# Four expert blocks in flight and an own table of places for the last chain

## What was changed

The two products of an expert block share one bank, half each, so that four blocks are in flight where two were; down follows four blocks later, not three. The first two blocks go up ahead of the last step of the first part. The last chain has a table of its own that spreads its pieces over places 2 to 65, several at one place where they follow each other on different engines, with gaps elsewhere; the end of the third chain is spread over places 0 to 44. GpSimd takes over the scaling that makes the residual's norm (with an inverse root of its own, after the one that the chain needs) and the mixer's residual; ScalarE takes over the skip product. The router does its top two on the logits and divides once. The sum over experts of the last chunk moves from GpSimd to one reduction on VectorE. In the table of the other chains some places move forward by two to four.

```diff
-LAG = 3
+LAG = 4
+UPS = 4
...
+THIRD_TAIL = dict(
+    copy_p1=0, values=1, divide=1, turn_y=4, copy_y=4, project=6, add_attention=8, rsqrt_3=8, residual=9, scale_twice=15,
+    turn_tokens=17, tokens_high=17, tokens_low=18, router=20, logits=20, first=24, second=27, router_exp=42, gates=44)
...
+LAST = dict(
+    last_layer=2, h_tokens=2, rsqrt_0=2, h_residual=3, x_rsqrt_0=3, normalise_0=5, x_norm_0=5, turn_0=6, scale_0=6,
+    mixer_in=7, copy_xc=7, convolve=7, silu_z=8, silu_xc=9, skip=9, turn_xc=10, copy_tok=10, running_sums=11, gate_y=11,
+    mixer_out=13, add_mixer=13, square_1=13, rsqrt_1=13, add_x=14, normalise_1=17, turn_1=18, scale_1=18, fc1_a=19,
+    gelu_a=19, fc1_b=22, gelu_b=22, fc2=25, add_mlp=25, square_2=25, rsqrt_2=25, x_rsqrt_2=26, normalise_2=29,
+    x_norm_2=29, turn_2=30, scale_2=30, qk_0=31, rotate_0=31, qk_1=33, rotate_1=33, fold=35, keys_a=35, keys_b=35,
+    make_values=37, copy_values=37, scores_0=38, mask_0=38, shift_0=39, scores_1=40, mask_1=40, shift_1=41, exp_0=42,
+    exp_1=42, copy_p0=43, probs_0=44, probs_1=47, copy_p1=47, values=48, divide=48, turn_y=50, copy_y=50, project=51,
+    add_attention=51, rsqrt_3=51, residual=52, scale_twice=54, turn_tokens=56, tokens_high=56, tokens_low=57,
+    router=59, logits=59, router_exp=61, first=61, second=63, gates=65)
...
@@ -135,7 +153,12 @@
     return out
 
 
-WHEN = (places_from(5), places_beside_gx(49), places_from(90), places_from(REST + 4))
+def into_tail(base, tail):
+
+    return {**places_from(base), **{name: REST + at for name, at in tail.items()}}
+
+
+WHEN = (places_from(5), places_beside_gx(49), into_tail(90, THIRD_TAIL), into_tail(0, LAST))
 
 
...
-    return 4 + n % 2 if n < 4 else RING[(n - 4) % 3]
+    return 4 + n % 2 if n < 6 else RING[(n - 6) % 3]
...
-        act_h = buf_g[:, NHB * CT:(NHB + 2) * CT].rearrange("p (b n) -> p b n", b=2)
         eo = buf_1[:, 0:CHUNK * NE * C].rearrange("p (t n) -> p t n", t=CHUNK)
+        act_h = buf_1[:, CHUNK * NE * C:CHUNK * NE * C + UPS * CT].rearrange("p (b n) -> p b n", b=UPS)
         ps = ctx.enter_context(nc.psum_tensor("ps", [P, 8, 512], F32))
...
+                        pe.wait_ge(wl_ready, 2 * PIECES)
+                        for k in range(UPS // 2):
+                            up(k)
...
                     pe.wait_ge(f_ready[g % LANES], g // LANES + 1)
-                for bank, hi, lo, done, free in ((0, w1_h, w1_l, e1_summed, silu_ready),
-                                                 (2, w3_h, w3_l, e3_summed, hh_ready)):
-                    if k >= 2:
-                        pe.wait_ge(free, k - 1)
-                    o = ps[0:rows, bank + k % 2, 0:CT]
-                    part = slice(b * P, b * P + rows)
-                    tokens = f_r[:, c * CT:(c + 1) * CT]
+                if k >= UPS:
+
+                    pe.wait_ge(hh_ready, k - UPS + 1)
+                part = slice(b * P, b * P + rows)
+                tokens = f_r[:, c * CT:(c + 1) * CT]
+                for n, (hi, lo) in enumerate(((w1_h, w1_l), (w3_h, w3_l))):
+                    o = ps[0:rows, k % UPS, n * CT:(n + 1) * CT]
                     pe.matmul(o, hi[:, part], tokens, start=True, stop=False)
-                    pe.matmul(o, lo[:, part], tokens, start=False, stop=True).then_inc(done, 1)
+                    mm = pe.matmul(o, lo[:, part], tokens, start=False, stop=True)
+                mm.then_inc(e_summed, 1)
...
-            pe.wait_ge(wl_ready, 2 * PIECES)
             done = 0
             for j in range(MOE_BLOCKS + LAG):
-                if j < MOE_BLOCKS:
+                if UPS // 2 <= j < MOE_BLOCKS:
...
 
             def silu(k):
                 rows = block_of_hidden(k % NHB)[0]
-                act.wait_ge(e1_summed, k + 1)
-                if k >= 2:
-                    act.wait_ge(hh_ready, k - 1)
-                act.activation(act_h[0:rows, k % 2, :], ps[0:rows, k % 2, 0:CT], ACT.Silu).then_inc(silu_ready, 1)
+                act.wait_ge(e_summed, k + 1)
+                act.activation(act_h[0:rows, k % UPS, :], ps[0:rows, k % UPS, 0:CT], ACT.Silu).then_inc(silu_ready, 1)
...
-            def rsqrt(g, n, eps, then=None):
+            def inverse_root(g, norm, scale, eps):
 
                 rows = tiles_of(g)
-                pool.wait_ge(squared[g % LANES], 4 * (g // LANES) + n + 1)
-                if then is not None:
-                    link(pool.tensor_scalar(row_v[:, 1, rows], row_s[:, rows], (1.0 + then) / C, eps * then,
-                                            ALU.mult, ALU.add))
-                link(pool.tensor_scalar(row_v[:, 0, rows], row_s[:, rows], 1.0 / C, eps, ALU.mult, ALU.add))
-                norms = 1 if then is None else 2
-                e, y, t = row_v[:, 0:norms, rows], row_t[:, 0, 0:norms, rows], row_t[:, 1, 0:norms, rows]
-                link(pool.tensor_tensor(y, e, exponent[:, 0:norms, rows], ALU.pow))
+                e, y, t = row_v[:, norm, rows], row_t[:, 0, norm, rows], row_t[:, 1, norm, rows]
+                link(pool.tensor_scalar(e, row_s[:, rows], scale, eps, ALU.mult, ALU.add))
+                link(pool.tensor_tensor(y, e, exponent[:, norm, rows], ALU.pow))
                 link(pool.tensor_tensor(t, y, y, ALU.mult))
                 link(pool.tensor_tensor(t, t, e, ALU.mult))
                 link(pool.tensor_scalar(t, t, -0.5, 1.5, ALU.mult, ALU.add))
-                pool.tensor_tensor(t, t, y, ALU.mult).then_inc(scaled[g % LANES], 1)
+                return pool.tensor_tensor(t, t, y, ALU.mult)
+
+            def rsqrt(g, n, eps, then=None):
+
+                pool.wait_ge(squared[g % LANES], 4 * (g // LANES) + n + 1)
+                if then is None:
+                    a = inverse_root(g, 0, 1.0 / C, eps)
+                else:
+                    a = inverse_root(g, 1, (1.0 + then) / C, eps * then)
+                a.then_inc(scaled[g % LANES], 1)
+
+            def x_norm(g):
+
+                rows = tiles_of(g)
+                pool.tensor_tensor(x_tok[:, rows, :], d_tok[:, rows, :],
+                                   row_t[:, 1, 0, rows].rearrange("p (a o) -> p a o", o=1).to_broadcast([P, GT, C]),
+                                   ALU.mult).then_inc(x_ready[g % LANES], 1)
+
+            def add_x(g):
+                pool.wait_ge(squared[g % LANES], 4 * (g // LANES) + 2)
+                pool.tensor_tensor(h_tok[:, tiles_of(g), :], h_tok[:, tiles_of(g), :], x_new[:, tiles_of(g), :],
+                                   ALU.add).then_inc(x_added[g % LANES], 1)
...
-                if k and k % NHB == 0:
+                if k and k % NHB == 0 and k < MOE_BLOCKS:
                     expert_sum(k // NHB - 1)
...
+                logits = ps[:, bank_of(g), 0:GT * NE].rearrange("p (j e) -> p j e", e=NE)
                 dve.wait_ge(lg_summed[g % LANES], g // LANES + 1)
-                dve.tensor_copy(l, ps[:, bank_of(g), 0:GT * NE].rearrange("p (j e) -> p j e", e=NE)
-                                ).then_inc(lg_ready[g % LANES], 1)
-                dve.wait_ge(lg_ready[g % LANES], 2 * (g // LANES) + 1)
-                link(dve.tensor_reduce(largest, l, AX.X, ALU.max))
-                dve.tensor_tensor(l, l, bcast(largest, NE), ALU.subtract).then_inc(lg_ready[g % LANES], 1)
...
+                link(dve.tensor_reduce(largest, logits, AX.X, ALU.max))
+                dve.tensor_tensor(l, logits, bcast(largest, NE), ALU.subtract).then_inc(lg_ready[g % LANES], 1)
+
+            def router_first(g):
+
+                l, t, x, index = own(lg, g), own(tmp8, g), own(all_expert, g), r_c[:, tiles_of(g)]
+                dve.wait_ge(lg_ready[g % LANES], g // LANES + 1)
...
             def router_gates(g):
-                a, b, c, e = (t[:, tiles_of(g)] for t in (r_a, r_b, r_c, r_d))
-                link(dve.tensor_tensor(c, a, b, ALU.add))
-                link(dve.tensor_scalar(c, c, 1e-9, None, ALU.add))
-                link(dve.reciprocal(e, c))
-                link(dve.tensor_tensor(a, a, e, ALU.mult))
-                link(dve.tensor_tensor(b, b, e, ALU.mult))
-                o1, o2 = own(oh1, g), own(oh2, g)
-                link(dve.tensor_tensor(o1, o1, bcast(a, NE), ALU.mult))
-                link(dve.tensor_tensor(o2, o2, bcast(b, NE), ALU.mult))
-                link(dve.tensor_tensor(tiles(gate, g), o1, o2, ALU.add))
+
+                e, o = own(ep, g), own(oh1, g)
+                both, every, inverse = (t[:, tiles_of(g)] for t in (r_a, r_b, r_d))
+                dve.wait_ge(lexp_ready[g % LANES], g // LANES + 1)
+                link(dve.tensor_tensor(o, e, o, ALU.mult))
+                dve.tensor_reduce(every, e, AX.X, ALU.add)
+                link(dve.tensor_reduce(both, o, AX.X, ALU.add))
+                link(dve.scalar_tensor_tensor(out=both, in0=every, scalar=1e-9, in1=both, op0=ALU.mult, op1=ALU.add))
+                link(dve.reciprocal(inverse, both))
+                link(dve.tensor_tensor(tiles(gate, g), o, bcast(inverse, NE), ALU.mult))
...
             weigh(CHUNKS - 1, 1)
```

(106 more changed lines are left out.)

10 lines of the change are left out of this document (removed).

## What the kernel has to compute

```python
def tok(x):                        # x: (32, 64, 75, 3): sequences, frames, joints, channels
    for i in range(3):             # channels 3 -> 128 -> 128 -> 64
        x = einsum('btvc,co->btvo', x, W[i])
        x = einsum('uv,btvo->btuo', A, x)
        x = (x + b[i] - m[i]) * (g[i] * rsqrt(v[i] + 1e-5)) + be[i]
        x = relu(x) if i < 2 else x
    return x.mean(axis=2)          # (32, 64, 64): 2048 tokens of 64

def attn(x):                       # a mixer and an MLP, each with a residual
    xc, z = split(layernorm(x) @ in_proj_w.T)
    xc = silu(conv3(xc)); z = silu(z)
    x = x + ((cumsum(xc, time) * sum(ssm_B * ssm_C) + xc * ssm_D) * z) @ out_proj_w.T
    return x + gelu(layernorm(x) @ fc1_w.T + fc1_b) @ fc2_w.T + fc2_b

def ffn(x):                        # attention with 4 heads, then 8 experts, the best 2 of each token
    x = x + causal_attention(rmsnorm(x)) @ wo.T
    flat = rmsnorm(x)
    weights = top2_renormalised(softmax(flat @ router_w.T))
    out = 0
    for e in range(8):             # hidden size 170
        out = out + weights[:, e:e+1] * ((silu(flat @ w1[e].T) * (flat @ w3[e].T)) @ w2[e].T)
    return x + out

h = tok(x); h = h + attn(norm(h)); h = h + ffn(norm(h))
```

## Baseline

| what | value |
| --- | --- |
| time, median of 3 runs | 911.72 us (910.86 to 912.46) |
| the profiled execution's own time | 910.44 us |
| its span | 908.3 us |
| busy share of TensorE, VectorE, ScalarE, GpSimd | 93%, 74%, 64%, 51% |
| chain that ended last, by engine | PE 74%, DVE 16%, ACT 4%, issue 2%, POOL 2% |

### Its profile

The page is one execution under the profiler, slowest core; times in us unless marked ns, Lnnn a source line. Parts: engine busy times, 40 slices in busy tenths (PEclk is TensorE's granted clock), DMA queues, the critical chain, the costliest instruction groups (busy, mean ns, idle before and its releaser), DMA issues.

```text
span 908.3 us, 17403 instructions
## 1 busy us (share of the span) xinstructions
PE 843.7 (93%) x6592; PEld 789.1 (87%) x6592; DVE 676.4 (74%) x1165; ACT 580.3 (64%) x947; POOL 465.7 (51%) x669
## 2 busy tenths in 40 slices
PE   4999999999999999999999999999988997778877
PEld 2999999989899999998989899999987986667777
DVE  5678777888886876977897877879778775653553
ACT  1676666676767667767766677776765765443532
POOL 3355555558665655566555655656545551322232
PEclk8999999999999999999999999999999999978988
DMA  3300100000100100000000100100100000000000
GB/s 121 111 11 21 21 10 11 21 18 5 22 18 5 23 16 7 22 16 8 22 10 13 22 11 13 22 10 14 22 1 22 6 8 1 4 4 4 4 4 9
DMA packets 25279, 16.21 MB, mean 18 GB/s; under 512 B 22274, under 2 KB 23924, under 8 KB 24954
## 3 DMA queue, kind: packets, MB, share of 16 engines
q1 hardware_dynamic: 25210, 15.29, 6.7%
HBM read 11.91 MB, written 3.38 MB: 17 GB/s over the span
## 4 chain that ended last, share of the span: by engine, by line
PE 74%; DVE 16%; ACT 4%; issue 2%; POOL 2%; DMA 1%; SPq 0%; DVEq 0%; POOLq 0%; ACTq 0%
PE ps L462 35%; PE ps L448 7%; PE ps L471 6%; PE ps L473 6%; PE ps L472 6%; DVE buf_r L1244 3%; PE ps L817 2%; DVE buf L1262 2%; PE ps L801 2%; DVE buf L1249 2%; PE ps L802 1%; PE ps L602 1%; PE ps L437 1%; DVE buf_g L1582 1%; PE ps L633 1%
## 5 line engine op out<-in xcount | busy, mean ns | idle before, releaser
L1062 POOL TENSOR_TENSOR buf<-buf,mean_a 128x300 f32<-128x300 f32 x510 | 384.6, 783 | 318.7 <-ACT buf L863 308.7
L462 PE MATMUL ps<-gcn_sb,buf 113*128 113x150 f32 x2736 | 391.5, 295 | 11.7 <-DVE buf_r L1244 10.7
L462 PEld LDWEIGHTS ps<-gcn_sb,buf 113*128 113x128 f32 x2736 | 361.0, 190 | 14.5 <-DVE buf_r L1244 12.9
L853 ACT ACTIVATE buf_r<-ps 128x450 fp32r<-128x450 f32 x342 | 186.8, 548 | 125.2 <-PE ps L462 125.0
L1244 DVE TENSOR_TENSOR buf_r<-ps,buf_r 128x450 fp32r<-128x450 f32 x342 | 209.6, 623 | 52.0 <-ACT buf_r L853 50.6
L863 ACT ACTIVATE buf<-ps,c,bn_t 128x900 f32<-128x900 f32 x171 | 188.4, 1102 | 89.1 <-PE ps L473 86.7
L1262 DVE TENSOR_REDUCE buf<-buf 128x12 f32<-128x900 f32 (+1 forms) x171 | 184.7, 1080 | 3.6 <-POOL buf L1062 3.5
L1249 DVE TENSOR_SCALAR buf<-ps 113x512 f32<-113x512 f32 x171 | 117.8, 689 | 91.8 <-PE ps L448 90.5
L471 PE MATMUL ps<-buf_r,w1g_h 128*128 128x450 f32 x342 | 142.7, 417 | 4.0 <-ACT buf L863 4.0
L473 PE MATMUL ps<-buf_r,w1g_l 128*128 128x450 f32 x342 | 125.4, 367 | 0.0
L472 PE MATMUL ps<-buf_r,w1g_h 128*128 128x450 f32 x342 | 125.1, 366 | 0.0
(11 more groups left out here) (179 smaller groups left out, 694.7 us busy)
## 6 DMA issues: line engine op xcount, KB each, us to landing
gx_rows<-gx_parts SPq DMA_DIRECT2D x22, 126.6 KB, 3.8
buf_g<-gx_rows SPq DMA_DIRECT2D x43, 63.3 KB
moe_sb<-moe SPq DMA_DIRECT2D x1, 2064.0 KB, 10.7
x_tile<-x SPq DMA_DIRECT2D x22, 84.4 KB, 3.6
buf_g<-gx_rows SPq DMA_DIRECT2D x43, 42.2 KB
tail_sb<-tail SPq DMA_DIRECT2D x1, 1269.5 KB, 6.2
buf_g<-gx_rows SPq DMA_DIRECT2D x43, 21.1 KB
gcn_sb<-gcn SPq DMA_DIRECT2D x1, 586.0 KB, 3.8
```

The costliest lines, as they stand in the source:

```text
L462: mm = pe.matmul(g_ps[:, v, at:at + 2 * V], h1[:, par, b, :], g("mix", BR)[:, b % 2 * 2 * V:(b % 2 + 1) * 2 * V], start=(k == 0), stop=(k ...
L853: act.activation(gh[:, par, v * HALF:(v + 1) * HALF], g_ps[:, v, :], ACT.Copy).then_inc(g_high, 1)
L1062: a = pool.tensor_tensor(split(h2w[:, par, :], SF)[:, cols, :], split(h2[:, par, :], SF)[:, cols, :], mean_a[:].rearrange("p (a v) -> p a ...
```

## Timing with the edit

The edit saved 3.3% of the run time.

The changed kernel takes 882.17 us (median of four runs, 881.07 to 885.35) against 911.96 us before: a ratio of 0.967, interval 0.965 to 0.970. The profiled execution has a span of 879.8 us against 908.3 us.

The account below looks back on a forecast made before the run. The prediction took latency to bind the expert stretch, where TensorE waits for chain pieces. From 911.7 us it took 24 us for idle time and slow clock and 1.5 us for the last sum, rounded to 887 us, range 872 to 901.

Parts of the forecast that it names:

- latency binds the expert stretch: Last 149 us before the final store: TensorE busy only 122.1 us, with late chain pieces holding the expert blocks behind them.
- 27 us of idle time and 10 us of slow clock: Expert stretch: the most that could be had, 37 us together, leaving about 112 us of work.
- two thirds of that, 24 us: Expert stretch: the part of the 37 us of idle time and slow clock forecast to come back.
- The end behind it: Last sum, 902.44 to 905.72 us on GpSimd: becomes one reduction and an add on VectorE, 1.5 us less.
- four blocks in flight and the gaps for the inverse roots: Expert stretch: four blocks cover a late product, the new table's gaps cover the inverse root; means to the 24 us.
- Nearly nothing of it touches the first part, which TensorE fills without a gap: Part before the expert stretch: the change was said to touch nearly nothing there; no gain was counted.
- GpSimd's longer work: Beside the chain: a second inverse root and the norm's scaling on GpSimd, said to cost nothing on the chain.
- The strongest way to the other side: Last chain: GpSimd's additions and pieces sharing places stall engines; nothing regained, some 5 us added, 916 us; slower given 0.06.

## Looking back

### Why the prediction was right

The change took the kernel from 911.96 to 882.17 us, and the forecast of 887 us (872 to 901) held. (Its sum, 911.7 less 24 less 1.5, is 886.2, which rounds to 886.)

**The main cause is the last chain's own table of places** (a place is the expert block beside which a piece of the chain is issued). With the last chain back on the table of the other chains, and all else as changed, the kernel took 910.53 us: 28.4 us lost of a gain of 29.8 us. With two blocks in flight instead of four the own table is still worth 21.7 us. The table brings this in two ways, and each was taken away alone. Without its extra places between an inverse root on GpSimd and the scaling that waits for it, the kernel took 895.46 us (13.3 us lost), and TensorE's wait for the scaled norms rose from 2.4 to 8.9 us. With ScalarE's and VectorE's pieces between the norms one place later, closer to or at the place of the TensorE piece that needs them, it took 899.58 us (17.4 us lost, in single runs 13 or 22 us) with the same work but one table load, and TensorE's idle time rose by 6.3 us, which is what its waits for pieces of the chain grew by. The reason lies in the order of issue: at a place TensorE issues the block up that lies four ahead, then down, then its piece of the chain, while ScalarE and VectorE reach their pieces of that place only behind the silu and the product of that same block up. A feeding piece (one that prepares what TensorE's piece reads) at the same place as its TensorE piece therefore makes TensorE wait for a whole round through both engines; one place earlier, a block's work covers most of the round.

**The bound was read rightly.** The prediction said that latency binds the expert stretch: 27 us of idle time and 10 us of slow clock could be had at most, and it took two thirds of that, 24 us. In the stretch, measured from the first product to the end of the last matmul, the idle time was 25.4 us and fell to 12.9 us, the clock kept back about 11.5 us and then 4.8 us, and the stretch went from 143.4 to 120.8 us: 22.6 us. The end behind it was put at 1.5 us and gave 0.9 us, since the one reduction took 1.91 us and the add behind it 0.29 us. That the time came out 4.8 us below the forecast is mostly the first part, which ended 5.1 us sooner without having been counted.

**Idle time and clock are linked, but not in step.** The prediction counted them as two terms. With the plain table TensorE was busy for 1.57 of 5 us during an inverse root, and in the next 5 us ran at a granted 0.50, the lower of its two levels (1.2 GHz), with its up matmuls 0.21 us apart instead of 0.12. The Trainium skill, in "TensorE: Matmul & The Clock Gate", Part 1, says that the gate goes by how busy TensorE has been recently; by that a wait of the chain slows the blocks behind it too, and these windows agree. With the norm scaling, residual and skip product back on VectorE, the stretch grew by 6.6 us, of which only 1.1 us is idle time, at a clock of 0.91 in place of 0.96. But the sum of the idle time does not give the clock: the kernel before had 25.4 us of it at a clock of 0.92, and the changed kernel with its table and its blocks in flight undone 26.5 us at 0.85.

**What was named as the means was only part of it.** The prediction named four blocks in flight and the gaps for the inverse roots. The kernel that has just these two means, with the last chain on the plain table plus the gaps and all else as changed, took 901.41 us: about 11 of the 29.8 us, just outside the range. So the forecast's two thirds held by the help of a means that it had not named, and that much is luck. With two blocks in flight and down three later the kernel took 893.96 us, so this part is worth 11.8 us with the own table, but only 5.1 us with the plain one (915.61 less 910.53 us): blocks in flight pay when the chain no longer stops TensorE. The gaps are worth 9 to 13 us. The slack of a place for the feeding pieces, by the median the largest single share, was not named.

**Two side steps failed.** "Nearly nothing of it touches the first part, which TensorE fills without a gap" was wrong: the first product of the experts started 5.1 us earlier. Between 600 and 700 us TensorE was busy for 93.38 us before and 97.34 us after, so there were gaps: from 40 to 753 us TensorE waited 10.7 us for a subtraction of VectorE in the steps before, and 4.7 us after. It is not the norm scaling, the residual and the skip product that left VectorE, since with these back on it the wait was 4.4 us and the start still 4 us earlier. The shorter router and the moved places remain; three of the waits before stand behind VectorE's pieces of the router, which points to the first, but neither was tried alone. And GpSimd's longer work was said to cost nothing on the chain, and no gain was counted for it; with it undone, together with ScalarE's skip product, the kernel took 889.38 us, so these moves are worth 7.2 us. One inverse root alone has a shorter power on the chain (1.01 us for four values a partition in the changed kernel, 1.64 us for eight before), and VectorE has fewer operations between the norms. Which of these carries the 7.2 us stays open.

**The strongest way to the other side** was that the chain keeps its length and stops the engines in order, with 916 us. It did not come: in the changed kernel VectorE began to write the last group's tokens for the experts 91 us after the first product (844.1 us), in the kernel before 109 us after it (867.0 us). That the kernel with both the table and the blocks in flight undone took 915.61 us is chance, since that way was told of the own table, which is gone there.

The parts' worths do not add: the own table, four blocks in flight, and the pieces moved from VectorE to GpSimd and ScalarE, each undone alone, lose 28.4, 11.8 and 7.2 us, 47.4 us against a gain of 29.8 us. In part each covers waits that the others cover too. In part the rest of the change makes the plain table dearer: with the table and the blocks in flight undone the expert stretch is 152.9 us, against 143.4 us in the kernel before. What the own table alone would bring to the kernel before was not run.

### What to carry to other kernels

Where a chain of small dependent pieces is issued in order beside a stream of large blocks, look at which place each engine reaches its piece, not only at the number of places: put a feeding piece at least one block of issue ahead of the piece that consumes it, and give a slow link (here an inverse root of several small steps) more. Do this before putting more blocks in flight, which was worth 5 us under the tight table and 12 us under the loose one. Price a wait of TensorE with the slower clock behind it, not by its idle time alone, and expect that price to vary: the same kernel lost 13 us in some runs and 22 us in others.

### What the runs showed of the hardware

The clock made small delays dear: moving ScalarE's and VectorE's pieces one place later added 6.3 us of idle time (12.9 to 19.2 us) but lengthened the stretch by 20 us in the profiled execution, at a mean granted clock of 0.85 in place of 0.96. The same kernel's runs spread from 894.8 us, at a mean clock of 0.981 over the whole run, to 904.47 us, at 0.966, against 881.07 to 885.35 us for the changed one.

ScalarE's table loads, 1.283 us each in every trace here, were cheap where they stood beside four blocks in flight: four more of them, 5.1 us, cost 1.0 us of the whole, which is within the spread of the runs. The Trainium skill, in "ScalarE: Activation LUTs", "What ACT_TABLE_LOAD costs", gives about 1283 ns a load; the traces agree.

VectorE's reduction of 128x1024 to 128x128 over the experts took 1.91 us, while that of 128x900 to 128x12 over the joints takes 1.08 us. The first reads its eight terms 64 elements apart and writes ten times as many results; no run tells which of the two costs the time.

GpSimd's power of 128x4 values took 1.01 us and that of 128x8 values 1.64 us, while its multiplications of 128x4 values took 0.20 us.
